# Last layer's attention: a new order of ScalarE's waves, falloffs and copies, and of VectorE's residual addition

## What was changed

In ScalarE's step the waves of the first sequence go ahead of the second copy of turned data, and the waves of the second sequence between this copy and the second copy of weighed data. The falloff is split: that of the first sequence goes between the second and the third copy of queries and keys, that of the second stays behind the fourth. On VectorE the residual addition goes between the damping of the first and of the second sequence. TensorE gets one wait for the residual addition in the one last step that has no pair of its own.

```diff
@@ TensorE
                 if back:
                     if this:
                         pe.wait_ge(v_taken, upto(p, 1))
+                    else:
+                        pe.wait_ge(y_taken, START + p - 1)
                     weigh(0, bB)
                     turn(1)
@@ ScalarE
-                def falloff():
-                    own_done = InOrder(act, act_own, p * 2)
-                    for s in range(2):
-                        k = 2 * u + s
-                        own_done(nc.scalar.activation(low[:, k, :], probs[:, k, :], ACT.Square))
-                        nc.scalar.activation(low[:, k, :], low[:, k, :], ACT.Exp, scale=-1.0 / PHI).then_inc(falloff_ready, 1)
+                def falloff(s):
+                    k = 2 * u + s
+                    nc.scalar.activation(low[:, k, :], probs[:, k, :], ACT.Square).then_inc(act_own, 1)
+                    act.wait_ge(act_own, p * 2 + s + 1)
+                    nc.scalar.activation(low[:, k, :], low[:, k, :], ACT.Exp, scale=-1.0 / PHI).then_inc(falloff_ready, 1)
@@
                 if back:
                     take_weighed(0)
-                    take_turned(1)
-                    take_weighed(1)
                 if this:
                     waves(0)
+                if back:
+                    take_turned(1)
+                if this:
+                    waves(1)
+                if back:
+                    take_weighed(1)
                 if after:
                     take_queries_and_keys(0)
                     take_queries_and_keys(1)
                 if this:
-                    waves(1)
+                    falloff(0)
                 if after:
                     take_queries_and_keys(2)
                     take_queries_and_keys(3)
                 if this:
-                    falloff()
+                    falloff(1)
@@ VectorE
                 def damp():
                     own_done = InOrder(dve, damp_own, p * 4)
                     for s in range(2):
+                        if s and back:
+                            residual()
                         k = 2 * u + s
@@
-                if back:
-                    residual()
                 if this:
                     damp()
+                elif back:
+                    residual()
```

## What the kernel has to compute

```python
def qrt_damping(x):
    return jnp.sin(C1 * x) * jnp.exp(-(x * x) / PHI) + jnp.cos(C2 * x)

q = split_heads(x @ Wq + bq); k = split_heads(x @ Wk + bk); v = split_heads(x @ Wv + bv)
scores = jnp.einsum('bhqd,bhkd->bhqk', q, k) / jnp.float32(math.sqrt(D_K))
scores = ttt_filter(scores)            # multiplies some scores by 1/PHI
attn = jax.nn.softmax(scores, axis=-1)
attn = attn * qrt_damping(attn)
ctx = jnp.einsum('bhqk,bhkd->bhqd', attn, v)
...
h = h + (ctx @ Wo + bo)
```

## The kernel as it stood

| | value |
|---|---|
| median of three runs | 8461.62 us |
| the profiled execution's own time | 8437.8 us |
| its span | 8436.0 us |
| PE, DVE, ACT busy, share of the span | 72%, 60%, 43% |
| 7100 to 7300 us, in this stage: PE, DVE, ACT busy of 200 us | 170.85, 161.65, 160.97 us |
| the same stretch: granted TensorE clock | 0.56 |
| first and last copy of queries and keys (L1456) | 6813.1, 7738.1 us |

### Its profile

How to read it: one execution, slowest core, us unless ns; L and a number is a source line. 1 busy time by engine, 2 the same in 40 slices (tenths; PEclk the granted TensorE clock), 3 DMA queues, 4 the chain that set the end, 5 groups by cost and what they waited for, 6 DMA issues and landing times. The chain is left out here.

```text
span 8436.0 us, 89417 instructions
## 1 busy us (share of the span) xinstructions
PE 6034.0 (72%) x27970; PEld 4444.7 (53%) x27970; DVE 5035.8 (60%) x10589; ACT 3635.5 (43%) x9925; POOL 1180.8 (14%) x1228
## 2 busy tenths in 40 slices
PE   6888888888778886074999609365677768887456
PEld 5666666766555665062666407233444446665233
DVE  7999999999523334015333501323788878778646
ACT  4565556555433332011222202244666658887100
POOL 0000000000000001760000277000000000000475
PEclk6555566555555555555555555555788755555555
DMA  1000000000000001140000115000000000000022
GB/s 24 1 1 1 1 1 1 1 1 1 1 1 0 0 0 33 21 134 8 0 0 0 42 28 152 29 0 0 4 1 1 1 3 0 0 0 0 27 63 81
DMA packets 161168, 139.80 MB, mean 17 GB/s; under 512 B 95663, under 2 KB 140402, under 8 KB 158926
## 3 DMA queue, kind: packets, MB, share of 16 engines
q1 hardware_dynamic: 130990, 110.86, 4.7%
q0 software_dynamic: 29856, 25.02, 1.4%
HBM read 94.20 MB, written 41.11 MB: 16 GB/s over the span
## 5 line engine op out<-in xcount | busy, mean ns | idle before, releaser
L2854 PE MATMUL L0t_bW<-L0t_w,L0t_hidden 128*124 128x64 f32 (+1 forms) x2560 | 519.8, 385 | 120.5 <-ACT L0t_hidden L2899 120.5
L2854 PEld LDWEIGHTS L0t_bW<-L0t_w,L0t_hidden 128*124 128x124 f32 x2560 | 479.4, 289 | 185.0 <-ACT L0t_hidden L2899 132.6
L2889 ACT ACTIVATE L0t_qk<-L0t_bP,L0t_inv 124x128 f32<-124x128 f32 x640 | 241.5, 378 | 271.7 <-PE L0t_bP L2802 271.3
L2411 ACT ACTIVATE L2f_probs<-L2f_probs,L2f_negmax 124x124 f32<-124x124 f32 x1024 | 316.5, 389 | 95.0 <-DVE L2f_negmax L2488 94.6
L3157 POOL MEMSET L0z_xT<- 1x496 f32 x2 | 1.0, 506 | 2229.2 <-POOLq L60 2229.1
L360 ACT ACTIVATE L1a_probs<-L1a_bS,L1a_negmax 124x124 f32<-124x124 f32 x512 | 178.4, 372 | 288.8 <-DVE L1a_negmax L395 288.8
L3022 DVE TENSOR_REDUCE L0t_score<-L0t_prod 124x4 f32<-124x64 f32 (+9 forms) x640 | 289.6, 512 | 2.2
L2732 DVE TENSOR_TENSOR L0t_prod<-L0t_v,L0t_e 124x64 f32<-124x64 f32 (+9 forms) x640 | 286.2, 520 | 3.5 <-ACT L0t_e L2944 3.5
L2727 DVE TENSOR_TENSOR L0t_prod<-L0t_qk 124x64 f32<-124x64 f32 (+9 forms) x640 | 284.2, 517 | 2.2
L3035 DVE TENSOR_REDUCE L0t_o<-L0t_prod 124x64 f32<-124x64 f32 (+9 forms) x640 | 278.3, 508 | 0.1
L2321 PE MATMUL L2f_bP<-ident,L2f_probs 124*124 124x124 f32 x1024 | 170.2, 309 | 133.1 <-ACT L2f_probsT L2416 93.0
(11 more groups left out here) (805 smaller groups left out, 16497.2 us busy)
## 6 DMA issues: line engine op xcount, KB each, us to landing
L1f_w<-in_L1f_w SPq DMA_DIRECT2D x188, 128.0 KB, 2.1
L3f_w<-in_L3f_w SPq DMA_DIRECT2D x93, 195.0 KB
L0f_w<-in_L0f_w SPq DMA_DIRECT2D x140, 128.0 KB, 2.1
L1f_sorted<-L1f_zeros SPq DMA_DIRECT2D x4, 1527.5 KB, 10.8
L1f_xs<-L1f_sorted SPq DMA_DIRECT2D x47, 130.0 KB, 2.5
L0f_sorted<-L0f_zeros SPq DMA_DIRECT2D x4, 1137.5 KB, 8.6
L0f_xs<-L0f_sorted SPq DMA_DIRECT2D x35, 130.0 KB, 2.6
L0t_frames<-in_L0t_frames SPq DMA_DIRECT2D x8, 532.0 KB, 13.7
```

Source lines behind the costliest of these rows:

```text
L2411: ins = nc.scalar.activation(p, p, ACT.Exp, bias=negmax[:, s % 2, n, e:e + 1])
L2854: mm = nc.tensor.matmul(region(k), hidden[:, k % 2, m, cols(k // 2)], w2[:, m, 0:width(k)], start=False, stop=(m == 1), skip_group_check=True)
```

## A guess before measuring

TensorE's order was taken to set the pace, with ScalarE's late copies delaying it: 2.1 us more per pair at the lower clock, about 1.1 at faster clock, over some 30 pairs 33 to 63 us, taken as 48; 8510 us, range 8460 to 8540.

## Measured

The kernel now needs 0.52% more time.

The changed kernel takes 8501.66 us (median of five runs, 8494.17 to 8514.37) against 8461.62 us (8446.87 to 8464.28): the medians are 40 us apart, and the ratio is 1.0052, 95% interval 1.0041 to 1.0063, which is 44 us (35 to 53). The profiled execution took 8505.13 us, its span is 8503.3 us. The two profiled spans are 67.3 us apart, more than the medians, so the stage is compared by itself. In both kernels the copy of the first weighed sequence occurs once a pair; by the view of that line's instructions, its first and last start bound 31 steps.

The account below looks back on a forecast made before the run.

Parts of the forecast that it names:

- VectorE's long wait was off the path: Last layer's attention: VectorE's wait for the output projection lies off TensorE's path; removing it should move little.
- the first waves delay the second turned copy: ScalarE: 3.3 us of waves against 1.27 us free bring this copy and the second weighing about 2.1 us later.
- The waves' move gives back the wait ahead of the third product of queries and keys: Waves gone from between ScalarE's copies of queries and keys: gives back 0.9 to 2.6 us.
- the falloff delays the last two copies of queries and keys: ScalarE: the first falloff, estimated at 3.3 us, stands ahead of these copies, and the first scores wait for them.
- The late turned copy: Experiments' rival: it alone is the cause; 40 to 65 us slower with waves alone moved; no chance given.
- Two terms of the sum: First scores' delay per pair: 2.1 us at the lower clock, about 1.1 where TensorE runs faster.
- The third term: Last two steps of the stage: the prediction gives no separate size, counting only some 30 pairs.

## Looking back

### Why the prediction was right, and where its sizes were off

The main cause: ScalarE's new order makes TensorE, whose work sets the pace of this stage, wait longer for copies. A step in which one new pair is started, and in which TensorE's clock stays at its lower level (0.50 granted), takes 32.87 us instead of 31.24: TensorE's idle time in it went from 3.65 to 5.64 us, its busy time from 27.59 to 27.22. Over all 29 such full steps the mean went from 30.77 to 32.52 us, of which 1.60 are idle time. That makes 50.7 us; the last two steps of the stage, which start no pair, were 6.5 us shorter, and the stage as a whole is 44.1 us longer in the profiled executions (medians of the kernel: 40 us apart). With ScalarE's two parts alone the kernel was 46 us slower (ratio 1.0055, 1.0036 to 1.0074); with VectorE's part alone it was unchanged (1.0005, 0.9994 to 1.0017).

- **That VectorE's long wait was off the path: right in the full steps, not in the last two.** With the residual addition moved by itself, VectorE's wait for the projection fell from 138.3 to 4.5 us over 26 pairs, and 132.0 us came up ahead of the first damping, which then waited for the falloff. An idle time that is only renamed is worth nothing. The Trainium skill, page "Perfetto Trace Analysis", section "Optimization Strategy", says to look for the gaps of the engine that one optimizes for, and for what blocks it. By that rule the gap to read here was TensorE's and not VectorE's longer one, and the trace agrees: in every order that made the kernel slower, TensorE idles 4.74 to 5.92 us in a step at the lower clock, against 3.65 before. At the stage's end VectorE was on the path: in the last two steps TensorE waited 8.8 us for the damping before and 2.1 after.
- **That the first waves delay the second turned copy: right.** The forecast had 3.3 - 1.27 = 2.1 us (its terms give 2.0); at the lower clock the wait ahead of the second weighing went from 1.23 to 3.19 us, 1.96 more. The waves' move gives back the wait ahead of the third product of queries and keys, also as forecast (0.9 to 2.6 us): it had been 0.87 us at the lower clock and 2.60 in steps with a stretch of full clock, 1.7 in the mean. With the waves alone moved the kernel was 31 us slower.
- **That the falloff delays the last two copies of queries and keys: right.** The first scores waited 1.64 us, 0.74 before. With the falloff alone moved, behind waves that had stayed, they waited 3.01 us and the kernel was 77 us slower; moving the waves as well takes 31 of these away, because the third and fourth products then run during the falloff. So the change is one coupled order, and the price of a part cannot be read without the other.
- **The late turned copy is not the cause by itself.** With that copy put back ahead of the waves, the wait ahead of the second weighing was 1.2 us again and the kernel was still 56 us slower than before: the wait had gone over to the second product of queries and keys, which needs a PSUM bank that the now later weighed copy frees. With the weighed copy put back as well, the kernel was as fast as before (1.0001, 0.9991 to 1.0011), and so was a step at the lower clock (31.31 and 31.24 us). The same waves and the same falloff still stood ahead of the last two copies of queries and keys there, but ScalarE ran through them. In the changed kernel it idles 1.38 and 1.08 us ahead of the first two of these copies, because TensorE, itself held up by the late turned copy, has not made the products yet; with both copies put back it waits for neither. So in the changed kernel the two engines wait for each other in turn; that this makes up the whole cost of the late copy is read from the traces, and no run isolates it.
- **The size: 48 us forecast, 40 us measured (8510 and 8501.66 us), and partly by luck.** Two terms of the sum were off and nearly cancelled. At the lower clock the forecast had the first scores 15.4 us after the first weighed copy's end, and they start at 14.9 (7228.90 - 7214.00), against 13.3 before: 1.6 us more a pair and not 2.1. ScalarE's instructions had been laid end to end, where the trace has most begin about 0.1 us before the one ahead of them ends (the square begins at 7224.46, the copy ahead of it ends at 7224.56). Where TensorE has a stretch of full clock the forecast had 1.1 us, and such steps went from 30.20 to 32.02 us, 1.8 more. The mean is 1.75 us a full step, where the forecast took 1.6. The third term stood at nothing: the last two steps, 6.5 us shorter. 4.3 of these come from the residual addition, with ScalarE's parts in place (46.75 us without its move, 42.42 with it), and 2.2 from ScalarE's parts (48.96 to 46.75).

### What to carry to other kernels

In a loop where one engine's fixed order sets the pace, list that engine's waits by releaser and lay out the releasing engine's work between the releases; an instruction put ahead of a release costs its length minus the idle time that stood there. A wait that disappears is a gain only if the pacing engine had it, and the last steps of a pipelined loop are to be looked at by themselves: another engine may set the pace there, as VectorE's damping did here. The price of the longer path is best read from steps at one clock: here they repeat to 0.1 us. Test the parts of a reorder alone and together, since they may share one gap, as here 31 and 77 us alone made 46 us together.

### What the runs showed of the hardware

- A change of ScalarE's function table shows as 1.28 us and nothing else: the copy ahead of it ends at 7214.00, the load runs from 7214.02 to 7215.30, the sine begins at 7215.31. The Trainium skill, page "ScalarE: Activation LUTs", section "What ACT_TABLE_LOAD costs", gives about 1.28 us for the load, which the trace confirms, and about 1.38 us more for a drain. The timeline has no room for that second part, and the measurement decides.
- TensorE's clock moved with the order of the waits. With the second turned copy put back ahead of the waves and the second weighed copy between them, the mean granted clock of the 29 full steps was 0.57, against 0.55 before; over the whole kernel its ten runs have 0.565 to 0.569 (mean 0.567), the thirteen of before in the same session 0.562 to 0.568 (mean 0.565). In that kernel the granted clock was 1.00 (2.4 GHz) from 7204.8 to 7209.6 us and 0.51, about the lower level of 1.2 GHz, from 7210.9 to 7231 us. TensorE had just waited 1.23 us for a turned copy before the weighing in the first of these stretches; in the kernel before, the same 1.23 us stood ahead of a weighing that stayed at the lower level, so these rows do not tell what raises it.
- Of the time that a stretch of full clock saves on TensorE, much comes back as waits. Before, a step with such a stretch has 24.8 us of busy time instead of 27.59, but TensorE then waits 2.60 us ahead of the third product of queries and keys instead of 0.87, and the step is 1.04 us shorter (30.20 and 31.24). In the changed kernel some steps with such a stretch are no shorter at all: 26.37 us busy instead of 27.22, 4.05 us of waiting ahead of the second weighing instead of 3.19, 32.87 us either way. So the higher clock with both copies put back was worth nothing in time: 0.45 us less busy and 0.52 more idle in a mean full step (26.33 to 25.88 and 4.44 to 4.96 us), which is 0.06 us longer, as a step at the lower clock is 0.07 longer.
- With the waves alone moved the clock took part in the cost: a step at the lower clock is 0.73 us longer (31.24 to 31.97), the mean full step 1.03 (30.77 to 31.80). The other 0.3 us are the smaller gain from stretches of full clock, 0.17 us a step (31.97 - 31.80) against 0.47 before (31.24 - 30.77). What sets how many such stretches there are stays open.
